# Attention and three further blocks on one core: the last steps of the attention in a written-out order

### Which function is being tuned?

```python
x = x + _layernorm(_L0_attn_ref(_layernorm(x), wq, wk, wv, wo))      # 32 heads of 16, causal
x = x + _layernorm(_L0_ffn_ref(_layernorm(x), gate, up, down, lora)) # 512 -> 1376 -> 512, silu gate
x = x + _layernorm(_L1_attn_ref(_layernorm(x), ...))                 # a mixer of 4 layers
x = x + _layernorm(_L1_ffn_ref(_layernorm(x), w1, s1, w2, s2, w3, s3))
...
    scores = jnp.einsum('bqhd,bkhd->bhqk', q, k) * scale
    scores = jnp.where(causal[None, None], scores, jnp.finfo(scores.dtype).min)
    probs = jax.nn.softmax(scores, axis=-1)
    out = jnp.einsum('bhqk,bkhd->bqhd', probs, v).reshape(b, s, d)
    return out @ wo
```

### Which lines change?

The order of the steps behind the last ONE is written out as a list, TAIL. Three tiles (tau 0, 2, 4) have their output product in it; each `wo` is cut into four portions of three matmuls, and other steps stand between the portions. Tile 6, the fourth of the first batch, goes to THEN_WO, so that five products stand behind the attention. FLIP of the last but one group of heads and the order of the TWO and PV steps change places, and the ring slots of these steps are written out. The first `o_turn` behind the attention writes bank 4 and the second bank 3, instead of 4 and 5; it waits for the last `wo` of FIRST_WO, no longer for its `y_wo`. The planner's FLOW is made anew from the changed list of events. The arithmetic is the same.

```diff
@@ -182,14 +182,10 @@
 
 
         ONE, TWO, TURN, FLIP, PV, PLACE, STACK, ALSO, LATE = range(9)
-        FIRST_WO = [tau for tau in range(NT) if ORD[tau] < TB]
-        THEN_WO = [tau for tau in range(NT) if ORD[tau] >= TB]
+        FIRST_WO = [0, 2, 4]
+        THEN_WO = [1, 3, 5, 6, 7]
         NPR = len(PAIRS)
         NQ = NPR // 2
-        def first_wo(n, part):
-            steps = (("o_turn", "o_hi", "o_lo"), ("wo",), ("y_wo",), ("y_stats", "y_rstd"), ("x_sum", "x_stats", "x_rstd"))[part]
-            return [(ALSO, (what,) + (0,) * (part > 2) + (FIRST_WO[n],), 0) for what in steps]
-
 
         ROUND = [(TWO, -2, 2, 0), (PV, -1, 1, 0), (ONE, 1, 2, 1), (TWO, -2, 3, 0), (PLACE, 0, 0, 0), (ONE, 1, 0, 2),
                  (ONE, 1, 1, 0), (TWO, -1, 3, 1), (PV, -1, 2, 0), (TWO, 0, 0, 2), (ONE, 2, 1, 1), (ONE, 2, 3, 0),
@@ -214,13 +210,24 @@
             PERIODS.insert(at_step + 1, (STACK, G, 0))
         tail = max(n for n, e in enumerate(PERIODS) if e[0] == ONE) + 1
         three_pairs = sum(e[0] in (ONE, TWO, FLIP) for e in PERIODS[:tail])
-        OUTPUTS = [[(0, 0)], [(0, 1)], [(0, 2), (1, 0)], [(1, 1)], [(1, 2), (0, 3)], [(2, 0), (0, 4)], [(2, 1)], [(2, 2), (3, 0), (1, 3)]]
-        PERIODS, rest = PERIODS[:tail], PERIODS[tail:]
-        for n, e in enumerate(rest):
-            PERIODS.append(e)
-            for parts in OUTPUTS[n * len(OUTPUTS) // len(rest):(n + 1) * len(OUTPUTS) // len(rest)]:
-                PERIODS += [step for part in parts for step in first_wo(*part)]
-        PERIODS += first_wo(3, 1) + first_wo(3, 2)
+
+        TAIL = [(TWO, 29, 3, 1), ("o_turn", 0), (PV, 14, 2, 0), (TWO, 30, 0, 1), (PLACE, 31, 0, 0), (PV, 14, 3, 0), ("o_turn", 1),
+                ("wo", 0, 0), ("wo", 0, 1), (TWO, 31, 0, 0), (TWO, 31, 1, 1), ("wo", 0, 2), ("wo", 0, 3), ("y_wo", 0), (TWO, 30, 2, 0),
+                ("y_stats", 0), (PV, 15, 0, 0), (TWO, 31, 3, 1), (TWO, 31, 2, 0), ("y_rstd", 0), ("o_turn", 2), ("wo", 1, 0),
+                ("wo", 1, 1), (TWO, 30, 1, 1), ("x_sum", 0), ("wo", 1, 2), (TWO, 30, 3, 0), ("x_rstd", 0), ("wo", 1, 3),
+                (PV, 15, 2, 0), (PV, 15, 3, 0), ("y_wo", 1), ("y_stats", 1), (PV, 15, 1, 0), (FLIP, 14, 0, 0), ("y_rstd", 1),
+                ("wo", 2, 0), (FLIP, 15, 0, 1), ("wo", 2, 1), ("wo", 2, 2), ("wo", 2, 3), ("y_wo", 2)]
+        PERIODS = PERIODS[:tail]
+        for what, g, *i in TAIL:
+            if what in (TWO, FLIP, PV, PLACE):
+                PERIODS.append((what, g, i[0]))
+                if what in (TWO, FLIP):
+                    ring[what, g, i[0]] = i[1]
+                continue
+            tau = FIRST_WO[g]
+            steps = {"o_turn": [("o_turn", tau), ("o_hi", tau), ("o_lo", tau)], "wo": [("wo_part", tau, *i) if i != [KD - 1] else ("wo", tau)],
+                     "y_wo": [("y_wo", tau)], "x_sum": [("x_sum", 0, tau), ("x_stats", 0, tau)]}
+            PERIODS += [(ALSO, step, 0) for step in steps.get(what, [(what, 0, tau)])]
         tiles_of = defaultdict(list)
         for what, g, i in PERIODS:
             tiles_of[what, g] += [i]
@@ -230,8 +237,6 @@
             for n, e in enumerate([e for e in RINGED if e[0] == what]):
                 nth[e] = n
         TWOS = [e for e in RINGED if e[0] == TWO]
-        for n, e in enumerate(RINGED[three_pairs:]):
-            ring[e] = n % 2
         pv_nth = {e: n for n, e in enumerate([e for e in PERIODS if e[0] == PV])}
 
         def all_of(what, pairs):
@@ -285,7 +290,7 @@
             return (o_hi, o_lo)[part][:, THEN_WO.index(tau) % 2, :, :]
 
         def o_bank(tau):
-            return bank[4 if tau in FIRST_WO else 4 + THEN_WO.index(tau) % 2]
+            return bank[4 if tau in FIRST_WO else 4 - THEN_WO.index(tau) % 2]
 
         def wo_bank(tau):
             return bank[5 if tau in FIRST_WO else THEN_WO.index(tau) % 2]
@@ -513,10 +518,12 @@
             put("PE", 0.65, "o_turn", tau, after=[("o_lo", FIRST_WO[n - 1])] if n else [])
             put("ACT", 0.65, "o_hi", tau, after=(("o_turn", tau),))
             put("DVE", 0.7, "o_lo", tau, after=(("o_hi", tau),))
-            put("PE", 2.9, "wo", tau, after=[("o_lo", tau)] + ([("y_wo", FIRST_WO[n - 1])] if n else []))
+            for k in range(KD - 1):
+                put("PE", 0.7, "wo_part", tau, k, after=[("o_lo", tau)] + ([("y_wo", FIRST_WO[n - 1])] if n else []))
+            put("PE", 0.7, "wo", tau, after=[("wo_part", tau, KD - 2)])
             put("ACT", 0.65, "y_wo", tau, after=(("wo", tau),), rank=0)
         for n, tau in enumerate(THEN_WO):
-            main(0.65, "o_turn", tau, after=(("o_lo", THEN_WO[n - 2] if n >= 2 else FIRST_WO[-1]), ("y_wo", FIRST_WO[-1])))
+            main(0.65, "o_turn", tau, after=(("o_lo", THEN_WO[n - 2] if n >= 2 else FIRST_WO[-1]), ("wo", FIRST_WO[-1])))
             put("ACT", 0.65, "o_hi", tau, after=[("o_turn", tau)] + ([("wo", THEN_WO[n - 2])] if n >= 2 else []), rank=0)
             put("DVE", 0.7, "o_lo", tau, after=(("o_hi", tau),), rank=0)
             if n:
@@ -1620,21 +1627,24 @@
                     else:
                         pe.wait_ge(sem("o_ready"), NQ)
                         after(pe, e, "o_lo", FIRST_WO[-1])
-                        after(pe, e, "y_wo", FIRST_WO[-1])
                     for k in range(KD):
                         ins = nc.tensor.transpose(o_bank(tau)[:, k * P:(k + 1) * P], y[:, ORD[tau], k * P:(k + 1) * P], ident[:, :])
                     ins.then_inc(sem("o_turn"), 1)
-                elif what == "wo":
+                elif what in ("wo_part", "wo"):
                     tau = i[0]
-                    after(pe, e, "o_lo", tau)
-                    pe.wait_ge(sem("wo_split"), 2 * KD)
-                    if tau in FIRST_WO:
-                        if tau != FIRST_WO[0]:
-                            after(pe, e, "y_wo", FIRST_WO[FIRST_WO.index(tau) - 1])
-                    elif two_before(tau) is not None:
-                        after(pe, e, "y_wo", two_before(tau))
-                    split_product(wo_bank(tau), lambda i, k: o_tile(tau, i)[:, k, :],
-                                  lambda i, k: W[i][:, 0, k, :], range(KD)).then_inc(sem("wo"), 1)
+                    ks = [i[1]] if what == "wo_part" else [KD - 1] if tau in FIRST_WO else range(KD)
+                    if ks[0] == 0:
+                        after(pe, e, "o_lo", tau)
+                        pe.wait_ge(sem("wo_split"), 2 * KD)
+                        if tau in FIRST_WO:
+                            if tau != FIRST_WO[0]:
+                                after(pe, e, "y_wo", FIRST_WO[FIRST_WO.index(tau) - 1])
+                        elif two_before(tau) is not None:
+                            after(pe, e, "y_wo", two_before(tau))
+                    ins = split_product(wo_bank(tau), lambda i, k: o_tile(tau, i)[:, k, :], lambda i, k: W[i][:, 0, k, :], ks,
+                                        start=ks[0] == 0, stop=ks[-1] == KD - 1)
+                    if what == "wo":
+                        ins.then_inc(sem("wo"), 1)
                 elif what == "xt":
                     s, tau = i
                     after(pe, e, "xn", s, tau)
```

### What does the profiler show before the change?

One profiled execution on the slowest core, in us unless ns is written; L12 is line 12 of the kernel. 1 busy time (PEld: TensorE's weight loads), 2 busy tenths in 40 slices (PEclk: granted clock), 3 DMA queues, 4 the chain that ended last, 5 costly groups with the idle time before them and its releaser, 6 DMA issues.

```text
span 772.5 us, 13049 instructions
## 1 busy us (share of the span) xinstructions
PE 728.8 (94%) x4471; PEld 538.2 (70%) x4471; DVE 519.3 (67%) x1138; ACT 396.6 (51%) x698; POOL 463.3 (60%) x677
## 2 busy tenths in 40 slices
PE   8999899999998878989999999999989999999995
PEld 7888455555554557867777878786877877688884
DVE  6986677777776289776759766888977666820114
ACT  5321488888887455425234545534555644553411
POOL 4635334543353225946477877958896795894833
PEclk9999999999999999999999999999999999999998
DMA  9004865556750022764762543435354231252301
GB/s 331 15 1 117 286 192 175 152 174 191 233 200 2 1 105 67 240 215 150 252 202 66 160 143 120 149 116 162 82 165 121 76 90 41 69 153 80 100 1 54
DMA packets 56994, 101.39 MB, mean 131 GB/s; under 512 B 13728, under 2 KB 17312, under 8 KB 55008
## 3 DMA queue, kind: packets, MB, share of 16 engines
q1 hardware_dynamic: 53392, 81.88, 34.9%
q0 software_dynamic: 3072, 18.09, 6.6%
q10 hardware_dynamic: 464, 0.59, 0.3%
HBM read 74.58 MB, written 27.00 MB: 131 GB/s over the span
## 4 chain that ended last, share of the span: by engine, by line
PE 68%; DVE 11%; POOL 8%; ACT 5%; issue 4%; DMA 3%; SPq 1%; DVEq 0%; ACTq 0%; POOLq 0%
PE psum L1697 21%; PE psum L1717 13%; PE psum L1541 7%; PE psum L1817 5%; PE psum L1804 4%; PE psum L1597 4%; PE psum L1511 2%; POOL wgu_lo L872 2%; PE psum L1748 1%; POOL h_lo L877 1%; PE psum L1601 1%; POOL rstd L852 1%; POOL wd_lo L872 1%; PE psum L1796 1%; PE psum L1740 1%
## 5 line engine op out<-in xcount | busy, mean ns | idle before, releaser
L1697 PE MATMUL psum<-xt_hi,wgu_hi 128*128 128x512 f32 (+1 forms) x352 | 140.8, 400 | 0.0
L1697 PE MATMUL psum<-xt_hi,wgu_lo 128*128 128x512 f32 (+1 forms) x352 | 139.2, 396 | 0.0
L1697 PE MATMUL psum<-xt_lo,wgu_hi 128*128 128x512 f32 (+1 forms) x352 | 138.5, 393 | 0.0
L872 POOL TENSOR_TENSOR wgu_lo<-raw,wgu_hi 128x512 fp32r<-128x512 f32 (+1 forms) x88 | 117.3, 1337 | 25.6 <-ACT wgu_hi L1052 24.9
L1466 DVE TENSOR_REDUCE negmax<-psum 128x2 f32<-128x512 f32 (+3 forms) x128 | 98.9, 821 | 36.1 <-PE psum L1601 35.9
L922 POOL TENSOR_SCALAR_AFFINE_SELECT probs<-probs 128x256 f32<-128x256 f32 x128 | 52.2, 408 | 103.0 <-ACT probs L1112 101.4
L1112 ACT ACTIVATE probs<-psum 128x1024 f32<-128x1024 f32 (+3 forms) x128 | 87.7, 704 | 29.0 <-PE psum L1804 26.7
L1052 ACT ACTIVATE wgu_hi<-raw 128x512 fp32r<-128x512 f32 (+1 forms) x88 | 54.4, 618 | 67.6 <-PE psum L1697 33.8
L1337 DVE TENSOR_TENSOR hf<-sg,psum 128x512 f32<-128x512 f32 (+1 forms) x44 | 30.0, 682 | 85.7 <-PE psum L1697 59.7
L872 POOL TENSOR_TENSOR wd_lo<-raw,wd_hi 128x512 fp32r<-128x512 f32 (+1 forms) x44 | 60.2, 1374 | 40.6 <-ACT wd_hi L1059 40.6
L1697 PEld LDWEIGHTS psum<-xt_hi,wgu_lo 128*128 128x128 f32 (+1 forms) x352 | 65.4, 186 | 15.5 <-issue 0.6
(11 more groups left out here) (223 smaller groups left out, 1546.1 us busy)
## 6 DMA issues: line engine op xcount, KB each, us to landing
raw<-full SPq DMA_DIRECT2D x60, 256.0 KB, 2.7
raw<-in_gu_t SPq DMA_DIRECT2D x40, 256.0 KB, 2.9
stage_w<-in_w SPq DMA_DIRECT2D x30, 256.0 KB, 3.0
full<-stage_w SPq DMA_DIRECT2D x30, 256.0 KB, 3.1
xt_hi<-turned POOLq DMA_DIRECT2D x7, 1024.0 KB, 5.3
xt_lo<-turned POOLq DMA_DIRECT2D x7, 1024.0 KB, 7.3
turned<-w_hi SPq DMA_DIRECT2D x52, 128.0 KB, 3.2
turned<-w_lo SPq DMA_DIRECT2D x26, 128.0 KB, 2.4
```

The lines of the kernel that those rows point to most:

```text
L872: nc.gpsimd.tensor_tensor(lo, src, hi.bitcast(F32), ALU.subtract).then_inc(sem("w_lo"), 1)
L1697: ins = nc.tensor.matmul(bank[q % 3][0:n, :], (wgu_hi, wgu_lo)[hi_w][:, q % 4, k, 0:n], XT[hi_x][:, k, ch * 512:ch * 512 + 512], start=ite ...
```

### How long did it take before?

| what | value |
|---|---|
| time, median of 3 runs | 775.48 us (774.37 to 776.17) |
| time of the profiled execution | 774.28 us |
| its span in the profile | 772.5 us |
| PE (TensorE) busy | 728.8 us, 94% |
| PEld (TensorE weight load) busy | 538.2 us, 70% |
| DVE (VectorE) busy | 519.3 us, 67% |
| ACT (ScalarE) busy | 396.6 us, 51% |
| POOL (GpSimd) busy | 463.3 us, 60% |
| chain that ended last | PE 68%, DVE 11%, POOL 8%, ACT 5%, issue 4%, DMA 3% |

### Did it help?

Change in run time: -1.1%.

Five runs of the changed kernel have a median of 767.5 us (764.38 to 770.14), five of the kernel before 775.48 us: ratio 0.9886, 95% interval 0.9845 to 0.9927; that is 8.0 us less by the medians and 8.8 us by the ratio. The execution profiled after took 770.04 us, one of the slower ones of its five.

The account below looks back on a forecast made before the run. TensorE was taken to bound the later blocks: 4 us and 3.5 us less, 0.7 us back for VectorE's extra o_lo, LoRA product some 7 us earlier. Most should reach the end: about 6.5 us less, 769.0 us, range 765.0 to 773.5 us.

Parts of the forecast that it names:

- Step one: Last attention steps: of 5.0 us TensorE waits (o_lo, row maximum), about 1 us returns at new joints, 4 us go.
- Step two: Between attention and next block's LoRA product: moved fourth product fills TensorE's waits of 2.5 and 1.6 us, 3.5 us off.
- Step three: Further on, behind the changed stretch: the planner's new order may cost a little; no size given.
- The strongest way to the other side: New order delays tiles 1 and 3, disturbs later blocks' weight supply: eats 7 us plus 2, 777.5 us; chance of slower 0.11.

### Why was the prediction right, and where its steps failed?

**The main cause.** TensorE's standstill in the last steps of the attention is gone. Between the last mask product and the first transposes behind the attention, the tail, it idled 7.0 of 29.4 us before and 0.03 of 18.2 us after. With the written-out order, its portions and its banks, but all four products still in place, the tail fell from 29.46 to 22.45 us, and the kernel took 768.57 us beside 779.11 us of the kernel before on the same chip (ratio 0.9869, against 0.9886 for the whole change). With the move of the fourth product alone it took 773.62 us there (ratio 0.9939). By these medians the two parts don't add up, but the runs differ in their mean granted clock, 0.990, 0.9895 and 0.986 in the median for the order, the move and the kernel before. At equal clock they do: one straight line per kernel through all 40 runs, time against mean granted clock, with one slope for all (5.3 us for each 0.01), puts at a clock of 0.988 the order 6.8 us, the move 3.1 us and the whole change 10.0 us under the kernel before (an estimate; it takes the falls of the clock as chance, and the five runs of the whole change were not taken beside the others). So the order with its portions carries about two thirds.

**Step one: of 5.0 us of waits in the tail, 1 us comes back, 4 us go.** Right in mechanism, too small in size. The four waits for o_lo (4.2 us) and the one for the row maximum (0.8 us) went, and with them three that the forecast had not counted: 0.8 us for the turned heads, 0.4 us for the probabilities, and 0.8 us in which the first transposes behind the attention waited for the copy of the fourth product; 7.0 us together. No new wait appeared in the tail. The portions have their share: with uncut products in the same order the tail was 20.96 us instead of 18.23 us, and the kernel takes 2.4 us more than the whole change by the same fit, because a product of 2.8 us in one piece holds back the score products behind it, and exp and the causal cut came late by 0.9 and 1.1 us.

**Step two: the moved product fills the waits between those transposes and the LoRA product (the border), another 3.5 us.** This step failed. TensorE's waits there were 4.7 us before (0.61, 2.48 and 1.62) and 5.2 us after (0.52, 0.63, 1.98 and 2.08), while the border grew from 21.50 to 23.89 us. The product did not slip into the waits: the planner put it together with the last product ahead of the transposes of tile 3, 24 matmuls from 286.70 to 292.29 us, though that tile's normed rows were ready at 288.2 us, and the wait for its xt_lo only came after them. VectorE is close behind: busy 21.89 of 24.0 us, it carries the chain there. With the last product put behind those transposes, the final wait was 0 instead of 2.08 us, but the border only 0.6 us shorter, 1.6 us of low clock included; at the full clock VectorE would have ended it, some 1.4 us sooner than with the change as it is (estimate, from its end in that run). Against the run with all four products in the attention, the whole change is 4.2 us shorter in the tail and 1.6 us longer at the border, and that 1.6 us would be some 3 us at equal clock (estimate: the granted clock there was 0.92 in the one run and 1.00 in the other, whose low clock fell into the LoRA product instead, 4.49 against 3.02 us). So up to the LoRA product the move is worth some 1 us, not 3.5 us. That it gives some 3 us in all, by the fit above, comes from a place where the forecast expected none, the next step.

**Step three: the planner's new order may cost a little.** It gained. From the LoRA product to the end 475.34 us became 473.33 us, though the LoRA product itself ran 1.5 us longer. TensorE's wait for the merged down weights fell from 4.4 to 2.1 us; it was 4.3 us in the run that kept four products in the attention, and 2.1 and 2.2 us in two others that had five behind it. The forecast had no row for this and could not size it; the run with the last product moved once more shows the other sign, 5.2 us of that wait and 478.17 us. The strongest way to the other side, a bad new order, was thus a real risk that did not occur.

**The sum.** Forecast 6.5 us less and 769.0 us; measured 767.5 us, 8.0 us less, in the range. Up to the LoRA product the forecast was some 7 us, and 8.8 us were measured. The stretches add up to 10.8 us less in the two profiled executions, and the fit at equal clock gives 10.0 us. The idle time was taken too small, the filling of the border too large, and the planner with the wrong sign; that errors of both signs offset each other in part is the luck in so near a hit.

### What carries over to other kernels?

Where an engine works through a fixed order, put other ready work between a step and the one that needs its result through two other engines, and cut a long block into portions if others wait for what is issued behind it; read the gain from the idle time of that engine in that stretch. Work that is moved into a later stretch with waits fills them only if it stands, in the order of that stretch, before the instruction that waits and not before what the waited-for chain needs next. If a change makes a planner run anew, give its outcome further on an own term of either sign. And where the runs of two kernels differ in granted clock, compare them at equal clock before reading which part gave what.

### What did the runs show of the hardware?

The changed kernel's five runs lay 5.8 us apart, 764.38 us at a mean granted clock of 0.993 to 770.14 us at 0.981, more than half of the effect. The 40 runs of six kernels lie within some 0.8 us (standard deviation) of the lines with 5.3 us for each 0.01 of that clock. In the profiled one TensorE's clock fell after 80 us (0.61 in the stretch to 85 us) and was at its lower level, 0.50 (1.2 of 2.4 GHz), to 100 us, though the engine was busy for 14.7 of those last 15 us. Ahead of that, from 75 to 80 us, it had been busy for only 3.04 us; in the kernel before it had been busy there for 3.26 us and kept 1.00. The Trainium skill ("TensorE: Matmul & The Clock Gate", What's actually happening) has the clock pass a gate with two states, set by how busy the engine has been; the 0.50 and 1.00 of these rows agree.

Standstills of nearly the same length had different consequences: after 1.98 us the kernel after went on at full clock, after 2.08 us seven of the twelve LoRA matmuls took 0.63 us instead of 0.39 us, and after 1.99 us in the run with the last product behind the transposes of tile 3, seven matmuls of the next product did. Where the clock fell behind a wait of that length, the fall cost some 1.5 us on top; that the wait brought it about is not shown, and I saw no rule in these rows for when.
